# Expert weights of a mixture-of-experts stage: converted ahead of the loop in part by GpSimd, or sorted experts with one chunk per step of the loop

## The edit

Only one expert's four chunks are now converted before the first product. VectorE ranks the experts by their number of pairs, largest first, right after the counts are known (`order_ready`), and slots are laid out in that order. SyncE reads the order and loads the first-ranked expert's four chunks. ScalarE makes their high parts, VectorE their low parts after the slot list. The other 28 chunks are loaded, and converted by one ScalarE pass and one VectorE pass, one in each of the loop's first 28 steps; weights lie in the order of rank, so TensorE addresses them by a tile's rank (`t_ranki`), while the biases are still found by the expert's number (`t_expi`). GpSimd converts nothing.

```diff
@@ -52,8 +52,8 @@
 CHUNK = 1024
-PIECES = list(range(6)) + list(range(8, 14)) + [6, 15, 7, 14]
-CONV_CHUNKS, POOL_CHUNKS, CHUNKS = 12, 22, 4 * E
+FIRST, CHUNKS = 4, 4 * E
+LATE = CHUNKS - FIRST
 BATCH = 3
 SPAN, HOTS = 15, 4
...
@@ -160,7 +160,8 @@
         kfT = B[:, 0:D]
         eT = B[:, 1536:1536 + 6 * P]
         silu_sb = [B[:, 8 * TILES * s:8 * TILES * (s + 1)] for s in range(2)]
-        stage = [B[:, CHUNK * (s + 1):CHUNK * (s + 2)] for s in range(3)]
+        late_stage = [B[:, CHUNK * (s + 2):CHUNK * (s + 3)] for s in range(2)]
+        first_stage = [A[:, 2 * WEXP + CHUNK * n:2 * WEXP + CHUNK * (n + 1)] for n in range(FIRST)]
         ident = sb("ident", [P, P])
...
@@ -225,10 +229,12 @@
         zero57, mx, sm, pfa, pfb = [gs(TILES) for _ in range(5)]
         lo2 = gs(2 * TILES).rearrange("p (w j) -> p w j", w=2)
         hi2 = gs(2 * TILES).rearrange("p (w j) -> p w j", w=2)
-        tot, pd, inc8, off, z8 = [gs(E) for _ in range(5)]
+        tot, pd, off = [gs(E) for _ in range(3)]
         pdi, pdj = [gs(E).bitcast(I32) for _ in range(2)]
         pint, lint = [gs(TILES).bitcast(I32) for _ in range(2)]
         vz = gs(P)
+        key, rank, end, ordf = [gs(E) for _ in range(4)]
+        m64, n64 = [gs(E * E).rearrange("p (a b) -> p a b", b=E) for _ in range(2)]
...
@@ -340,22 +347,26 @@
                 o = OT + quarter * n
                 sp.dma_start(A[64:128, o:o + quarter], A[0:64, o:o + quarter]).then_inc(toep_copied[n], 16)
-            sp.wait_ge(S["text_done"], TRIPLES)
-            for n in range(CHUNKS):
-                if n == CHUNKS - 4:
-
-                    sp.wait_ge(S["rows_dumped"], 16 * GROUPS)
-                    sp.dma_start(A[:, b2_at:b2_at + E * D], b2d).then_inc(S["b2_loaded"], 16)
-                m = n - 3
-                if m >= POOL_CHUNKS:
-
-                    sp.wait_ge(S["w_free_dve"], m - POOL_CHUNKS + 1)
-                elif m >= 0:
-                    sp.wait_ge(S["w_free_pool"], m + 1)
-                piece, c = PIECES[n // 2], n % 2
-                sp.dma_start(stage[n % 3], wts[piece * P:(piece + 1) * P, CHUNK * c:CHUNK * (c + 1)])\
-                    .then_inc(w_loaded[n % 3], 16)
-
+            def expert(n):
+                return sp.value_load(ord_i[0:1, n // 4:n // 4 + 1], min_val=0, max_val=E - 1)
+
+            def chunk(e, n):
+                return wts[bass.ds(e * (2 * P) + P * (n // 2 % 2), P), CHUNK * (n % 2):CHUNK * (n % 2 + 1)]
+
+            sp.wait_ge(S["rows_dumped"], 16 * GROUPS)
+            sp.dma_start(A[:, b2_at:b2_at + E * D], b2d).then_inc(S["b2_loaded"], 16)
+            sp.wait_ge(S["order_ready"], 1)
+            e = expert(0)
+            for n in range(FIRST):
+                sp.dma_start(first_stage[n], chunk(e, n)).then_inc(w_loaded[n], 16)
+
+            def load_late(m):
+                if m >= 2:
+                    sp.wait_ge(S["late_low"], m - 1)
+                sp.dma_start(late_stage[m % 2], chunk(expert(FIRST + m), FIRST + m)).then_inc(late_loaded[m % 2], 16)
+
+            load_late(0)
+            load_late(1)
             for k in range(NT):
                 s = k % 2
                 for u in range(SUB):
...
@@ -365,6 +376,8 @@
                         sp.wait_ge(S["mm1_done"], 4 * k - 4)
                     sp.dma_start_transpose(xhl[s].rearrange("p (b u r) -> p b u r", b=4, u=SUB)[:, :, u, :],
                                            xs[s][:, ROW * u:ROW * u + 2 * D]).then_inc(x_turned[s], 16)
+                if 2 <= k < LATE:
+                    load_late(k)
         @block.gpsimd
         def _(pool):
...
@@ -431,23 +444,10 @@
             inv_std(TRIPLES - 1, 0, "t")
-            def weights_low(n):
-                pool.wait_ge(S["w_hi"], n + 1)
-                o = chunk_at(n)
-                nc.gpsimd.tensor_tensor(A16[:, o + 2048:o + 2048 + CHUNK], stage[n % 3], A16[:, o:o + CHUNK], ALU.subtract)\
-                    .then_inc(S["w_free_pool"], 1)
-
-            for n in range(CONV_CHUNKS):
-                weights_low(n)
-
             for k in range(TRIPLES2):
                 pool.wait_ge(S["xhi_dve" if k % 2 else "xhi_ready"], k // 2 + 1)
                 nc.gpsimd.tensor_tensor(X16[:, 3 * k:3 * k + 3, 1, :], x64[k % 2].rearrange("p (s d) -> p s d", d=D),
                                         X16[:, 3 * k:3 * k + 3, 0, :], ALU.subtract).then_inc(S["row_ready"], 1)
-                if k - 2 in LN_CHUNKS:
-                    weights_low(LN_CHUNKS[k - 2])
-            for n in range(CONV_CHUNKS + len(LN_CHUNKS), POOL_CHUNKS):
-                weights_low(n)
...
@@ -540,15 +540,9 @@
             def weights_high(n):
-                act.wait_ge(w_loaded[n % 3], 16 * (n // 3) + 16)
+                act.wait_ge(w_loaded[n], 16)
                 o = chunk_at(n)
-                if n < POOL_CHUNKS:
-                    nc.scalar.activation(stage[n % 3], stage[n % 3], ACT.Copy, scale=WSCALE).then_inc(S["w_scaled"], 1)
-                    act.wait_ge(S["w_scaled"], n + 1)
-                    nc.scalar.activation(A16[:, o:o + CHUNK], stage[n % 3], ACT.Copy).then_inc(S["w_hi"], 1)
-                else:
-                    nc.scalar.activation(A16[:, o:o + CHUNK], stage[n % 3], ACT.Copy, scale=WSCALE)\
-                        .then_inc(S["w_hi"], 1)
+                nc.scalar.activation(A16[:, o:o + CHUNK], first_stage[n], ACT.Copy, scale=WSCALE).then_inc(S["w_hi"], 1)
...
@@ -559,10 +553,6 @@
                 nc.scalar.activation(silu_sb[n % 2].rearrange("p (b e) -> p e b", e=8),
                                      bank(4 + n % 4, 8 * TILES).rearrange("p (e b) -> p e b", b=TILES), ACT.Silu)\
                     .then_inc(S["silu_done"], 1)
-
-                if n % 2 == 1 and 3 <= n <= 2 * CONV_CHUNKS:
-                    weights_high(n // 2 - 1)
-            weights_high(CONV_CHUNKS - 1)
             act.wait_ge(S["h1_ready"], 32)
...
@@ -602,10 +592,6 @@
                 if k + 2 < TRIPLES2:
                     rows_high(k + 2)
                 gate_copy(k)
-                if k in LN_CHUNKS:
-                    act.wait_ge(S["prefill_done"], 16)
-                    act.wait_ge(S["x64_ready"], 6)
-                    weights_high(LN_CHUNKS[k])
                 for g in range(GROUPS):
                     if 3 * (k + 1) == BOUNDS[g + 1]:
...
@@ -620,8 +606,6 @@
             act.wait_ge(S["x64_ready"], TRIPLES2)
             act.wait_ge(S["gate_done"], TRIPLES2)
-            for n in range(CONV_CHUNKS + len(LN_CHUNKS), POOL_CHUNKS):
-                weights_high(n)
             act.wait_ge(S["cw_ready"], 1)
             act.dma_start(rows[0:TOKENS, D:ROW // 2].rearrange("(j p) e -> p j e", p=P),
...
@@ -629,8 +613,13 @@
             act.wait_ge(S["rows_dumped"], 16 * GROUPS)
             act.wait_ge(S["cw_dumped"], 16)
             act.wait_ge(S["lo_split"], 1)
-            for n in range(POOL_CHUNKS, CHUNKS):
+            for n in range(FIRST):
                 weights_high(n)
+
+            def late_high(i, par):
+                act.wait_ge(late_loaded[par], 16 * i + 16)
+                nc.scalar.activation(A16[:, bass.ds(4096 * i + (4096 * (FIRST // 2) + CHUNK * par), CHUNK)], late_stage[par],
+                                     ACT.Copy, scale=WSCALE).then_inc(S["w_hi"], 1)
             def gelu(k, first):
...
@@ -647,7 +636,14 @@
             act.wait_ge(S["slots_ready"], 1)
             gelu(0, True)
-            with act.Fori(1, NT) as i:
+            late_high(0, 0)
+            gelu(1, False)
+            late_high(0, 1)
+            with act.Fori(1, LATE // 2) as i:
+                for par in range(2):
+                    gelu(2 * i + par, False)
+                    late_high(i, par)
+            with act.Fori(LATE, NT) as i:
                 gelu(i, False)
...
@@ -970,12 +966,27 @@
             g.sync()
             g(v.tensor_copy(tot, j3(incl)[:, TILES - 1, :]))
             g(v.tensor_tensor(incl, incl, cnt, ALU.subtract))
-            g.add(v.memset(z8, 0.0))
             g(v.tensor_scalar(pdi, tot, float(SUB * P - 1), None, ALU.add))
             g(v.tensor_scalar(pdj, pdi, 8, 8, ALU.arith_shift_right, ALU.logical_shift_left))
-            g(v.tensor_copy(pd, pdj))
-            g(v.tensor_tensor_scan(inc8, pd, z8, 0.0, ALU.add, ALU.add))
-            g(v.tensor_tensor(off, inc8, pd, ALU.subtract))
+            g.add(v.tensor_copy(pd, pdj))
+
+
+            def inner(a):
+                return a.unsqueeze(1).broadcast_to((P, E, E))
+
+            def outer(a):
+                return a.unsqueeze(2).broadcast_to((P, E, E))
+
+            g(v.scalar_tensor_tensor(out=key, in0=tot, scalar=float(E), in1=rev_sb[:, :], op0=ALU.mult, op1=ALU.add))
+            g(v.tensor_tensor(m64, inner(key), outer(key), ALU.is_gt))
+            g.add(v.tensor_reduce(rank, m64, AX.X, ALU.add))
+            g(v.tensor_tensor(n64, m64, inner(pd), ALU.mult))
+            g(v.tensor_reduce(off, n64, AX.X, ALU.add))
```

(88 more changed lines are left out.)

## The program it belongs to

```python
h = tok_ref(x, ...)                                   # patches @ W, class token, positions
h = concatenate([h, txt_ref(x_txt, ...)], axis=1)     # three tables, two of them projected
h = h + attn_ref(layernorm(h), ...)                   # silu(conv(x, k) + x * D), conv over axis 0
h = h + ffn_ref(layernorm(h), ...)

def ffn_ref(x, w_gate, W1, b1, W2, b2):               # E = 8, 256 -> 1024 -> 256
    gate = softmax(flat_x @ w_gate.T)
    topk_scores, topk_idx = top_k(gate, 2)
    cw = (one_hot(topk_idx, 8) * topk_scores[..., None]).sum(axis=1)
    h = gelu(einsum('td,edh->teh', flat_x, W1) + b1)
    y = einsum('teh,ehd->ted', h, W2) + b2
    return einsum('ted,te->td', y, cw)
```

## Baseline

| what | value |
|---|---|
| median of 3 runs | 1118.48 us (1117.06 to 1120.15) |
| profiled execution | 1117.26 us, span 1115.5 us |
| PE busy | 909.0 us (81%) |
| DVE busy | 707.4 us (63%) |
| POOL busy | 527.5 us (47%) |
| ACT busy | 372.9 us (33%) |
| convolution's products | 168 to 225 us |
| gate and slot lists | 305 to 403 us |
| first product of the loop | 412 us |

### Its profile

One profiled execution on the slowest core, in us unless ns is written; L12 is line 12 of the kernel. 1 busy time (PEld: TensorE's weight loads), 2 busy tenths in 40 slices (PEclk: granted clock), 3 DMA queues, 4 the chain that ended last, 5 costly groups with the idle time before them and its releaser, 6 DMA issues.

```text
span 1115.5 us, 27387 instructions
## 1 busy us (share of the span) xinstructions
PE 909.0 (81%) x8357; PEld 776.3 (70%) x8358; DVE 707.4 (63%) x1878; ACT 372.9 (33%) x702; POOL 527.5 (47%) x412
## 2 busy tenths in 40 slices
PE   6887849925612239999999999999999999999995
PEld 4664529824501128888888888888888888888884
DVE  8917884899599956465555655556465565655552
ACT  1003428845661113232332323323233232323321
POOL 5682543425560033455545545455454545546443
PEclk9998988955555559999999999999999999999998
DMA  7750055464374323434444444444444444344342
GB/s 184 182 146 1 1 113 172 134 220 140 105 243 84 127 61 55 79 66 81 71 71 76 72 80 67 76 76 69 79 71 76 71 75 77 66 81 71 71 66 29
DMA packets 128650, 102.84 MB, mean 92 GB/s; under 512 B 84218, under 2 KB 116353, under 8 KB 128225
## 3 DMA queue, kind: packets, MB, share of 16 engines
q0 software_dynamic: 26448, 39.21, 21.5%
q1 hardware_dynamic: 78460, 47.49, 16.7%
q10 hardware_dynamic: 23704, 15.65, 4.7%
HBM read 48.86 MB, written 32.49 MB: 73 GB/s over the span
## 4 chain that ended last, share of the span: by engine, by line
PE 62%; DVE 19%; DMA 7%; issue 4%; POOL 4%; ACT 2%; SPq 1%; DVEq 1%; POOLq 0%; ACTq 0%
PE PS L1266 11%; PE PS L1267 10%; PE PS L1268 10%; PE PS L1282 10%; PE PS L1281 10%; PE PS L1283 10%; DMA arena<-in_table,idx 4%; DVE arena L867 3%; DVE arena L908 2%; DVE arena L1007 2%; DMA ring_arena<-in_wts 2%; DVE arena L1006 2%; POOL arena L380 1%; DVE stats_all L874 1%; DVE stats L802 1%
## 5 line engine op out<-in xcount | busy, mean ns | idle before, releaser
L476 POOL DMA_INDIRECT out_rows<-arena,sid x128 | 224.5, 1754 | 305.6 <-DVE arena L1089 265.2
L643 ACT ACTIVATE arena<-PS,b_sb 128x256 f32<-128x256 f32 x512 | 214.5, 470 | 461.5 <-PE PS L1268 453.3
L1266 PE MATMUL PS<-arena 128*128 128x256 f16 x1024 | 280.2, 274 | 27.1 <-DMA arena<-arena 15.2
L1267 PE MATMUL PS<-arena 128*128 128x256 f16 x1024 | 279.9, 273 | 0.0
L1268 PE MATMUL PS<-arena 128*128 128x256 f16 x1024 | 279.9, 273 | 0.0
L1281 PE MATMUL PS<-arena 128*128 x1024 | 279.2, 273 | 0.0
L1282 PE MATMUL PS<-arena 128*128 x1024 | 279.2, 273 | 0.0
L1283 PE MATMUL PS<-arena 128*128 x1024 | 279.1, 273 | 0.0
L1081 DVE SCALAR_TENSOR_TENSOR arena<-PS,arena 128x512 f32<-128x512 f32 x64 | 44.2, 691 | 266.3 <-issue 250.7
L462 POOL DMA_INDIRECT arena<-rows,sid x128 | 134.2, 1048 | 108.1 <-DVEq L1046 66.1
L1068 DVE TENSOR_TENSOR arena<-arena 128x512 f16<-128x512 f32 x256 | 177.9, 695 | 8.8
(11 more groups left out here) (210 smaller groups left out, 1015.3 us busy)
## 6 DMA issues: line engine op xcount, KB each, us to landing
ring_arena<-in_wts SPq DMA_DIRECT2D x32, 512.0 KB, 3.9
out_rows<-arena ACTq DMA_DIRECT2D x1, 7296.0 KB, 25.3
ring_arena<-in_xP SPq DMA_DIRECT2D x18, 384.0 KB, 4.1
arena<-arena SPq DMA_DIRECT2D x4, 1024.0 KB, 13.5
rows<-arena ACTq DMA_DIRECT2D x1, 3840.0 KB, 15.4
rows<-arena ACTq DMA_DIRECT2D x1, 2304.0 KB, 10.1
arena<-rows,sid POOLq DMA_INDIRECT x128, 2.8
arena<-arena SPq DMA_TRANSPOSE x128, 2.4
```

The lines of the kernel that those rows point to most:

```text
L476: pool.indirect_dma_start(out, bass.IndirectOffsetOnAxis(ap=sid[:, c:c + 1], axis=0), ys[k % 2][:, D * u:D * (u + 1)], None, compute_op=AL ...
L643: nc.scalar.activation(hg[q][:, 256 * c:256 * (c + 1)], bank(2 + q, 256, 256 * c), ACT.Gelu, bias=b1_sb[:, bass.ds(e * FCH + (2 * q + c), 1)],
L1266: t.matmul(dst, hi, xhi[s][:, 256 * c:256 * (c + 1)], start=c == 0, stop=False)
L1267: t.matmul(dst, hi, xlo[s][:, 256 * c:256 * (c + 1)], start=False, stop=False)
```

## Timing with the edit

New time over old: 0.9762, so faster.

The changed kernel takes 1091.78 us (median of four runs, 1090.72 to 1093.42) against 1118.58 us for the kernel before: a ratio of 0.9762 with a 95% interval of 0.9743 to 0.9781, 26.8 us less.

The account below looks back on a forecast made before the run. The prediction took the expert loop as bound by TensorE, with the gain ahead of it: 6 + 4 + 10 + 9.5 - 4.3 - 1.5 = 24 us, so 1118.5 - 24 = 1094.5, likeliest 1094 us, range 1085 to 1104 us.

Parts of the forecast that it names:

- the loop hides the conversions: Expert loop: TensorE bounds it, so the added load, ScalarE copy and VectorE pass in 28 steps fit; 1 to 2 us allowed.
- The feared loss of 1.5 us per step: Expert loop: if loads delay transposes or gathers, or VectorE falls behind, TensorE waits in 28 steps: 1135 us; slower 0.05.
- The first gather: Ahead of the loop: four low parts instead of two fit under the 9 us of first gather and transposes, costing nothing.
- Convolution, 6 us predicted: Convolution: without ScalarE's conversion work, group 20 is added by about 205 us instead of 211.44, a gain of 6 us.
- Layer norm, 4 us predicted: Layer norm: one chunk's conversion, 0.95 + 1.06 + 2.12 us, leaves the chain of waits, a gain of 4 us.
- 10 us of lost waits: Gate: six VectorE operations on the chain, stretched while GpSimd converts, lose 10 us that the change saves.
- 1.4 us of added work: On the chain: some seven small VectorE operations at 0.2 us for the experts' order add 1.4 us.
- 9.5 us less: Slot lists: eight VectorE low-part passes of 1.13 us with their gaps go, saving 9.5 us.
- 2.9 us more: On the chain: finding the rank and expert of each tile adds 2.9 us.

## Afterwards

### Why the prediction came out as it did

The prediction had 1094 us, range 1085 to 1104 us, faster with 0.92. The time was 1091.78 us. The main cause of the 26.8 us saved lies ahead of the loop: ScalarE and GpSimd passes that converted weights beside the convolution, the layer norm and the gate stood in VectorE's and ScalarE's way. Putting both back on dummy data, without the weight loads of these stages, lengthened these three stages by 8.4, 3.9 and 12.3 us. The second cause is eight VectorE passes between the one-hot rows, 9.1 us when put back. What the change adds takes 3.1 us of that back in the slot list, 1.7 us in the gate, and 2.5 us from the first gather to the end: 24.6 + 9.1 - 3.1 - 1.7 - 2.5 = 26.4 us; by the two traces the stages are 26.75 us shorter. The 1.7 us of the gate are what is left when its 10.5 us are taken from the 12.3. The medians of the runs close less well: both put back gave 23.1 us and the eight passes 8.4, 2.2 us less than their stages, where the start of the convolution alone scatters by 3 us between executions.

By stages the prediction's terms add up to 23.7 us less. It fell short by 3.0 us in the convolution and 1.9 in the gate, and had 0.3 to 1.0 us too much in the layer norm, in the slot lists and from the first gather to the end, so part of the misses cancel in the total.

- **That the loop hides the conversions: right.** A step takes TensorE some 10.6 us, and VectorE's and ScalarE's extra 1.22 and 1.06 us fit. With loads and passes taken out of the loop it ran 703.62 us instead of 705.31, so they cost 1.7 us (1.0 to 2.4 us over the executions that have them); 1 to 2 us had been allowed. The feared loss of 1.5 us per step did not come, though the DMA share in those steps rose from 0.43 to 0.54. The first gather grew from 9.13 to 9.79 us, which the prediction had put at nothing. It stayed so with no conversion in the loop. The trace places the growth: GpSimd's second gather instruction took 0.96 us in the kernel before, with VectorE's two low-part passes (for the fp16 low parts of weights) over, and 1.88 us in the changed kernel, beside the third and fourth of the four passes. No run takes these passes away, so that they are the reason is not shown by an experiment.
- **Convolution, 6 us predicted, 9.0 measured: the term was too small.** That ScalarE holds TensorE's groups back was right: with ScalarE's passes alone put back, two silus and two passes filled it for 3.70 us per pair of groups where TensorE needs 3.22, and the stage grew by 5.5 us. In the changed kernel the backlog at the end of the stage, in which VectorE adds a group and takes its statistics in turn, began 6.0 us earlier, as predicted. But ScalarE's conversion work was held to be the only thing in the way, and the backlog itself to be fixed, 1.9 us per group. The backlog was not fixed: in the kernel before, additions in it took 1.75 and 2.32 us while GpSimd worked, and 0.53 us after the change, 3.0 us together. GpSimd's passes put back alone lengthened the stage by 5.0 us, 3.8 of them by a later start of the backlog, so they too held the groups up. The two causes overlap and may not be added.
- **Layer norm, 4 us predicted, 3.7 measured: right.** One chunk's 0.95, 1.06 and 2.12 us stood in the chain of waits. With ScalarE's passes put back alone the stage kept its length (-0.2 us), with GpSimd's alone it grew by 1.9 us, with both by 3.9.
- **Gate, 10 us of lost waits predicted and 1.4 us of added work; 10.5 us less measured.** The mechanism was right and its size too small, as the eight scans were left out: they took 3.49 us beside GpSimd's passes and 1.44 us without. Over the two traces the stretched operations on the chain lose 12.2 us, 10.1 of them without the scans. The nine passes put back cost 12.3 us with ScalarE's beside them and 12.65 without, but not on the same operations: they ran without gaps for 21.9 us and were over before the scans. So the scans' 2.05 us rest on the two traces alone. The sort's work is 2.0 us of nine small operations in place of two, 1.7 us net.
- **What holds VectorE's two-operand operations up is the other engine's reading, not its being busy.** Beside GpSimd passes with two SBUF operands a two-operand operation of VectorE lasted 2.43 us, as long as one pass; beside GpSimd fills of about the same total length (21.0 and 21.9 us) it took its own 0.63 us. It is not the whole account: a conversion of 8 elements with one SBUF operand took 1.96 us beside a reading pass instead of 0.17, and a copy of 8 elements waited 5.54 us for the fills. The Trainium skill, "SBUF — State Buffer", section "SBUF: two separate sides", says that VectorE and GpSimd share one pair of ports under an exclusive lock, and that a VectorE operation with two SBUF inputs meets it only against a GpSimd operation that reads SBUF. The runs agree: 2.43 us beside passes that read, 0.63 us beside fills.
- **Slot lists, 9.5 us less and 2.9 us more predicted: 6.6 against 6.0 measured.** The eight passes cost 9.1 us when put back, VectorE being busy 62.16 of 63.11 us there, and the rank and expert of each tile take 5.49 us of VectorE's timeline where the expert alone took 2.42, 3.1 us more.
- **The weight loads were not a cause.** With both engines' passes back but no loads, the DMA share in the convolution was 0.16 instead of 0.45, and the stage was still 71.65 us long beside 72.21 in the kernel before. Some 0.6 us are left that they may have cost there, by one execution of each.

### What to carry to other kernels

Preparation work that an engine does "beside" a stage is free only if that stage waits for none of the engines it uses: look up the stage's own limit, and then move the work to a stage with another one, here a loop that TensorE bounds and that took 28 loads and 56 passes for 1.7 us. In a chain of VectorE operations on SBUF operands, compare two calls of the same operation with and without GpSimd at work; where one takes 0.63 and the other 2.16 us, the chain waits for GpSimd's passes. Here nine of them in a row, 21.9 us together, cost a stage of 26.6 us another 12.3 to 12.65 us. Costs found on two engines of the same stage overlap, so they are measured together before they are summed.

### What the runs showed of the hardware

- An fp32 copy of 8 elements per partition took 5.54 us beside a row of GpSimd fills of 1.75 us each (21.02 / 12) and got its turn only when the last fill ended, so it waited for more than one of them. Operations with two SBUF operands beside a row of reading passes got in after every pass (2.43 us each).
- Reductions, with one SBUF operand, ran at 0.63 us beside the same passes that stretched their neighbours to 1.77 and 2.43 us. One operand is no safe mark, though: the conversion of 128x8 fp32 to int32 in the kernel before took 1.96 us beside such a pass, and 0.17 us in the changed kernel.
- GpSimd was slower beside VectorE as well: ahead of the loop its second gather instruction took 1.88 us beside VectorE's passes over 128x1024 elements, and 0.96 us in the kernel before, where they were over.
- In the steps of the loop that converted, the indirect scatters on GpSimd took 1.99 us instead of 1.76 in the kernel before, and TensorE's loop hardly felt it. The group of GpSimd's scatters from 415 to 715 us in the changed kernel, the mean ns of one behind the busy us:

```profile
L476 POOL DMA_INDIRECT out_rows<-arena,sid x56 | 111.7, 1994 | 112.3 <-DVE arena L1108 99.0 <-issue 13.3
```
